# The opening stage of a four-layer kernel: from two loop turns to one written-out sequence

## Chip, cores and metric

One core of one Trainium2 chip. The metric is the device time of one execution in microseconds (us); before, three runs had a median of 1081.44 us (1080.5 to 1084.77).

## The reference, cut to what matters

The kernel computes four sub-layers over x of shape (16, 256, 128): a Mamba-2 block with a memory pool, a mixture of eight experts plus a shared one, a 16-head attention, and a second mixture of experts, each with a residual sum and a layer norm. The change touches only what the Mamba block needs of every token ahead of its scan:

```python
xn = x * rsqrt(mean(x * x, axis=-1, keepdims=True) + EPS) * norm_w
zxbcdt = xn @ in_w.T
dt = zxbcdt[..., D_INNER + CONV_DIM:]                    # 4 heads
dt = jax.nn.softplus(dt + dt_bias)
dA = exp(dt * -exp(A_log))                               # its running sums in time are what the scan needs
```

## The kernel before, in words

The program is a sequence of blocks; between blocks all engines meet at a barrier (`released`, and the end of each `nc.Block`). The first block is `prepare` (lines 92 to 316), the second `mamba` (337), then for each of two layers a token stage `ffn_tokens` (885) and the experts. Within a block each engine runs its own written list, and semaphores order the engines.

The 4096 tokens lie as 32 tiles of 128 tokens (`X`, 128 partitions x 32 x 128). `prepare` does this:

- **SP queue** (135 to 141), one hardware queue, in this order: all constants `C` (841 KB: identity, triangles, the selector pattern and so on), the first half of x (1 MiB, rows of 512 bytes), all Mamba weights `W` (1411 KB), the second half of x, the router weights `F`, then the first layer's expert weights (`load_experts`).
- **VectorE** (161 to 210): casts of constants; `SEL`, the selector, 96 x 8192 (167); for each half of x squares, their sums and the scaling of the mean (169 to 175); between the halves the weights are scaled (180 to 189); copies of two small products of weights (194 to 198), which TensorE makes (283 to 290). Then a loop of two turns: four units of four tiles are scaled by the reciprocal root (205), and four copies take the raw time steps out of PSUM (208).
- **GpSimd** (145 to 156): zeroes `Z`, sets `POWER`, raises the mean squares to the power -1/2 for each half (150), and in the loop copies each evacuated unit into the kept transposes `XNT` (156).
- **TensorE** (279 to 306): the small products; in each turn 16 transposes (four units, 297), then 16 matmuls of a transposed tile with the four time-step columns (304), each in two passes.
- **ScalarE** (260 to 275): in the loop it evacuates a transposed unit to `XNS`, times the norm weight (266); then the exponentials and the logarithm of the softplus.
- **The tail** (214 to 256): softplus in single VectorE operations (217 to 225), the products with A, three matmuls that cumulate over time (308 to 310), a split of the sums into three bf16 parts that add up to the fp32 value, in 20 operations on 32 columns each (236 and 244), four transposes of the parts (314), and copies to `CUMT` and its negative (253, 254).

Every copy of time steps and every transpose waits for its buffer: four PSUM banks for transposes, four for time steps. The token stage in front of the experts (963: transposes of a unit; 953: four matmuls a unit, of two passes each, with the eight router columns; 945: ScalarE's evacuation into `XNT`) has the same form as the new sequence.

Of the kernel before, what the change touches and what calls it, by code (L numbers as in the profile page):

```python
# [6 lines left out]
BF16 = mybir.dt.bfloat16  # L7
F16 = mybir.dt.float16
ALU = mybir.AluOpType
# [3 lines left out]
P = 128  # L13
B, T, D = 16, 256, 128
NT = B * T // P
TT = T // P
# [75 lines left out]
def prepare(nc, sb, ps, sem, dram, k):  # L92

    XN4 = sb("XN4", [P, 4, 4, D])
    XNS = sb("XNS", [P, 4, 4 * P])
    SQ = sb("SQ", [P, NT // 2, D])
# [6 lines left out]
    CUM = sb("CUM", [P, TT, B * MH])  # L103
    PARTS = sb("PARTS", [P, SLOTS, TT, 96], BF16)
# [3 lines left out]
    s_c, s_wa = sem("const_loaded"), sem("wa_loaded")  # L108
    s_x = [sem(f"x_loaded{half}") for half in range(2)]
    s_pow, s_zt, s_f = sem("power_set"), sem("zero_tile"), sem("zeros_stored")  # L110
    s_idb = sem("bf16_consts")
    s_mk, s_mkc = sem("mk"), sem("mk_copied")
    s_prod, s_prodc = sem("products"), sem("products_copied")
    s_link = sem("dve_links")
    lanes, turns = range(4), UNITS // 4
    s_ms, s_rs = sem("mean_square"), sem("rstd")
    s_xn = [sem(f"xn{p}") for p in lanes]
    s_tr = [sem(f"xn_transposed{p}") for p in lanes]
    s_ev = [sem(f"xn_evacuated{p}") for p in lanes]
    s_cp = [sem(f"xn_kept{p}") for p in lanes]  # L120
    s_dt = [sem(f"dt_raw{p}") for p in lanes]
    s_dtc = [sem(f"dt_copied{p}") for p in lanes]
    s_sp = sem("softplus_act")
    s_abs = sem("abs_done")
    s_spd = sem("softplus_dve")
    s_cum = sem("cumulated")
    s_parts = sem("parts_split")
    s_cumt = sem("parts_transposed")
    s_done = sem("parts_kept")

    X, C, W = k.X, k.C, k.W
    with nc.Block() as block:
        @block.sync
        def _(sp):
            sp.dma_start(C[:], dram["const"]).then_inc(s_c, 16)
            sp.dma_start(X[:, 0:16], dram["x"][0:8].rearrange("b (t p) d -> p (b t) d", p=P)).then_inc(s_x[0], 16)
            sp.dma_start(W[:], dram["wa"]).then_inc(s_wa, 16)
            sp.dma_start(X[:, 16:32], dram["x"][8:16].rearrange("b (t p) d -> p (b t) d", p=P)).then_inc(s_x[1], 16)
            sp.dma_start(k.F[:], dram["wf"]).then_inc(s_f, 16)
            load_experts(sp, dram, k, 0)  # L140
            sp.wait_ge(s_f, 16)

        @block.gpsimd
        def _(pool):
            nc.gpsimd.memset(k.Z[:], 0.0).then_inc(s_zt, 1)
            nc.gpsimd.memset(k.POWER[:], -0.5).then_inc(s_pow, 1)
            pool.wait_ge(s_pow, 1)
            for half in range(2):
                pool.wait_ge(s_ms, half + 1)
                nc.gpsimd.tensor_tensor(RS[:, 16 * half:16 * half + 16], MS[:, 16 * half:16 * half + 16],  # L150
                                        k.POWER[:], ALU.pow).then_inc(s_rs, 1)
            ahead(pool, s_cp)
            with pool.Fori(0, turns) as j:
                for p in lanes:
                    pool.wait_ge(s_ev[p], j + 2)
                    nc.gpsimd.tensor_copy(k.XNT[:, bass.ds((turns * p + j) * 512, 512)], XNS[:, p]).then_inc(s_cp[p], 1)

        @block.vector
        def _(dve):
            link = Links(dve, s_link)  # L160
            dve.wait_ge(s_c, 16)
            nc.vector.tensor_copy(IDB[:], k.c("ident"))
# [4 lines left out]
            link(nc.vector.tensor_copy(k.SEL[:], k.c("sel")[0:96].unsqueeze(2).broadcast_to((96, TURNS * MH, T))))  # L167

            def mean_squares(half):
# [2054 lines left out]
```

## Time and profile before

| | us |
|---|---|
| three runs, median | 1081.44 |
| the profiled execution | 1082.48 |
| its span, first to last instruction | 1080.7 |
| TensorE matmul busy | 874.0 (81%) |
| VectorE busy | 720.7 (67%) |
| ScalarE busy | 503.8 (47%) |
| GpSimd busy | 482.3 (45%) |

The profile is of one execution. Times in its timeline count from the span's start. A row of the timeline gives start, duration, engine, line of the kernel, operation and tiles, the number of instructions merged, and in brackets the idle time of the engine before it with what ended that. PE is TensorE, DVE VectorE, ACT ScalarE, POOL GpSimd. The clock column is the granted TensorE clock as a share of 2.4 GHz (0.50 is 1.2 GHz). Busy shares are averages over stages with different limits, so a change to one stage is read from that stage's own rows.

### The profile page before, as it was taken

What the parts mean: (1) busy time and instruction counts of PE and PEld (TensorE: products, weight loads), DVE (VectorE), ACT (ScalarE), POOL (GpSimd) and SP (SyncE); (2) the same over time, 40 slices, a digit from 0 to 9 for tenths busy, and PEclk for the clock granted to TensorE, in tenths of its full rate; (3) what the DMA queues carried; (4) which work ended last, traced back from release to release, by engine and by line L of the source; (5) the groups of instructions that cost most, each with busy time, mean ns of one, the idle gap of its engine ahead of it and who ended that gap; (6) DMA issues with size and microseconds to landing.
All of it is one profiled execution on the core that took longest, in us unless ns stands there. A gap on an engine that the chain in (4) does not pass through costs nothing. (4 is left out here: it accounts for less than half of the span.)

```text
span 1080.7 us, 25341 instructions
## 1 busy us (share of the span) xinstructions
PE 874.0 (81%) x8753; PEld 714.6 (66%) x8753; DVE 720.7 (67%) x1949; ACT 503.8 (47%) x1052; POOL 482.3 (45%) x674
## 2 busy tenths in 40 slices
PE   1779999999998689894468888888886977999950
PEld 0667888888885579794245555555554967999950
DVE  6358988989885664464587777777761265566545
ACT  0344544554452122461663666666664211566624
POOL 3102211222112337464464676667521067777763
PEclk9879999999996689897685999999998588999985
DMA  8060000000000011333372323322200012333515
GB/s 299 0 294 2 1 0 0 0 0 0 0 0 0 1 32 52 84 90 105 53 205 48 61 51 51 58 60 49 49 3 2 1 43 71 91 99 102 172 49 154
DMA packets 61593, 65.73 MB, mean 61 GB/s; under 512 B 12240, under 2 KB 53200, under 8 KB 60448
## 3 DMA queue, kind: packets, MB, share of 16 engines
q1 hardware_dynamic: 48544, 44.13, 15.5%
q0 software_dynamic: 12960, 20.37, 7.1%
q8 instruction: 60, 0.98, 0.4%
q14 instruction: 29, 0.24, 0.1%
HBM read 27.41 MB, written 24.03 MB: 48 GB/s over the span
## 5 line engine op out<-in xcount | busy, mean ns | idle before, releaser
L1746 DVE TENSOR_REDUCE attention_MXA<-ps 128x4 f32<-128x1024 f32 x128 | 154.9, 1223 | 48.9 <-PE ps L1898 48.5
L1813 ACT ACTIVATE XNT<-ps 128x512 f32<-128x512 f32 x256 | 140.7, 596 | 78.8 <-PE ps L1901 77.3
L1093 POOL DMA_INDIRECT by_token<-experts_ZS,experts_ID x117 | 112.9, 965 | 52.2 <-DVE experts_ZS L1227 33.3
L1087 POOL DMA_INDIRECT sorted<-experts_ZS,POS x96 | 93.9, 978 | 90.8 <-DVE POS L1165 62.1
L1365 PE MATMUL ps<-experts_XGT,experts_WC 128*128 128x128 f32 x936 | 125.2, 278 | 0.2 <-DVE experts_XGT L1214 0.2
L1577 POOL DMA_DIRECT2D ROWS<-QK x192 | 108.0, 566 | 36.3 <-POOLq L1440 8.9
L1365 PEld LDWEIGHTS ps<-experts_XGT,experts_WC 128*128 128x128 f32 x936 | 115.4, 194 | 0.5 <-DVE experts_XGT L1214 0.5
L1889 PE MATMUL ps<-ROWS 50*128 50x256 bf16 x512 | 106.3, 288 | 11.0 <-DMA ROWS<-QK 7.6
L1893 PE MATMUL ps<-ROWS 53*128 53x256 bf16 x512 | 102.4, 278 | 0.7 <-ACT XNT L1813 0.5
L1898 PE MATMUL ps<-SI,DL 64*128 64x64 bf16 x1024 | 98.3, 196 | 0.0
L1901 PE MATMUL ps<-SI,DL 64*128 64x64 bf16 x1024 | 94.7, 191 | 0.0
L1898 PEld LDWEIGHTS ps<-SI,DL 64*128 64x128 bf16 x1024 | 86.9, 100 | 5.9
L1901 PEld LDWEIGHTS ps<-SI,DL 64*128 64x128 bf16 x1024 | 83.9, 97 | 3.3
L435 POOL TENSOR_TENSOR mamba_YSQ<-mamba_YSQ 128x256 f32<-128x256 f32 x16 | 11.8, 735 | 165.3 <-ACT mamba_YSQ L663 165.2
L1927 PE MATMUL ps<-XNT,attention_VSA 128*9 128x256 f32 x1024 | 69.0, 388 | 18.1 <-DVE attention_YAA L1754 16.9
L1889 PEld LDWEIGHTS ps<-ROWS 50*128 50x128 bf16 x512 | 47.7, 96 | 47.5 <-issue 18.5
L1300 ACT ACTIVATE experts_SG<-ps 128x256 f32<-128x256 f32 x117 | 44.9, 383 | 70.1 <-PE ps L1365 67.7
L1227 DVE COPY experts_ZS<-ps 128x128 f32<-128x128 f32 x117 | 34.2, 292 | 62.0 <-PE ps L1373 58.9
L1294 ACT ACTIVATE experts_WC<-W 128x512 f32 x117 | 72.3, 623 | 5.0 <-issue 4.5
L1373 PE MATMUL ps<-WD,experts_HG 128*128 x468 | 71.3, 276 | 1.1 <-DVE experts_HG L1219 1.1
L1325 PE MATMUL ps<-XNT,W 128*128 128x256 f32 x256 | 68.7, 417 | 1.3 <-PEq L908 1.3
L1373 PEld LDWEIGHTS ps<-WD,experts_HG 128*128 128x128 f32 x468 | 61.5, 192 | 1.5 <-issue 1.5
(296 smaller groups left out, 2182.1 us busy)
## 6 DMA issues: line engine op xcount, KB each, us to landing
sorted<-Z SPq DMA_DIRECT2D x3, 2580.0 KB, 15.2
experts_XG<-sorted SPq DMA_DIRECT2D x117, 64.5 KB, 1.8
ROWS<-QK SPq DMA_DIRECT2D x192, 32.0 KB
ROWS<-QK POOLq DMA_DIRECT2D x192, 32.0 KB, 8.2
W<-w SPq DMA_DIRECT2D x2, 2304.0 KB, 13.4
experts_ZS<-by_token SPq DMA_DIRECT2D x6, 512.0 KB, 5.4
WD<-wd SPq DMA_DIRECT2D x2, 1152.0 KB, 17.4
by_token<-experts_ZS,experts_ID POOLq DMA_INDIRECT x117, 2.3
```

The source lines that it names most:

```text
L1087: nc.gpsimd.indirect_dma_start(out=xs[c], out_offset=bass.IndirectOffsetOnAxis(ap=k.POS[:, c, n:n + 1], axis=0), in_=ZS[c][:, n], in_offse ...
L1093: nc.gpsimd.indirect_dma_start(out=ys[c], out_offset=bass.IndirectOffsetOnAxis(ap=ID[:, g:g + 1], axis=0), in_=OG[:, g % RING, 0:D], in_of ...
L1294: nc.scalar.activation(WC[:, g % KEPT_W], W1[:, bass.ds(one, 1), :].rearrange("p a f -> p (a f)"), ACT.Copy).then_inc(s_wc, 1)
L1365: last = nc.tensor.matmul(bank(p, i * P, i * P + P), WC[:, g % KEPT_W, i * P:i * P + P], XGT[:, p], start=True, stop=True)
L1373: last = nc.tensor.matmul(bank(p, 2 * P, 3 * P), HG[:, p, f * P:f * P + P], WD[:, bass.ds(one, 1), f].rearrange("p a f -> p (a f)"), start ...
L1577: engine.dma_start(k.RW[r:r + AD, i, p, :, at], k.QK[64 * hh:64 * hh + 64, i, PAIRS[c][i], cols]).then_inc(s, 16)
L1746: nc.vector.tensor_reduce(MX[:, p].rearrange("p t (b a) -> p b t a", b=2)[:, :, :, m], ps[:, 1024 * (m % 2):1024 * (m % 2) + 1024].rearran ...
L1813: nc.scalar.activation(PR[:, h // 4 % 2, other % 4], bank(1, h), ACT.Exp, scale=BASE[other % 2]).then_inc(s_ex, 1)
L1889: nc.tensor.matmul(o1, k.RW[r1, 0, p1, i1 // 2, x1 * T + t * P:x1 * T + t * P + P], k.RW[r1, 1, p1, i1 // 2, x1 * T:x1 * T + T], start=Tru ...
L1893: nc.tensor.matmul(o2, k.RW[r2, 1, p2, h2 // 2, x2 * T + t * P:x2 * T + t * P + P], k.RW[r2, 0, p2, h2 // 2, x2 * T:x2 * T + T], start=Tru ...
L1898: last1 = nc.tensor.matmul(o1[:, at:at + HROWS], k.DL[d1, 0, m], k.SI[d1, i1 // 2], start=False, stop=(m == 1))
L1901: last2 = nc.tensor.matmul(o2[:, at:at + HROWS], k.DL[d2, 1, m], k.SI[d2, h2 // 2], start=False, stop=(m == 1))
```

## The change

All of it is in `prepare`, and in one constant. Loads: x comes in four quarters, the first at the head of the queue, then the identity alone, then only the time-step weights and the norm weight (five columns), three more quarters, and the rest of the constants and weights behind. Squares move from VectorE to ScalarE, one quarter at a time; VectorE sums them. The loop of two turns becomes one written sequence of eight units: VectorE scales unit by unit, TensorE transposes unit u + 1 ahead of the time-step matmuls of unit u, ScalarE evacuates into `XNT` directly, and the matmuls read it there (`XNS` and GpSimd's copies go). The casts of constants, the selector and the weight scaling stand behind the scalings on VectorE. The small products follow the last time step. The parts are split on all 128 columns at once (three casts, two subtractions), which needs another order of the columns, so the selector's pattern is changed too. Lines that only rename semaphores, and old lines that are printed above, are left out.

```diff

 def prepare(nc, sb, ps, sem, dram, k):

-    XN4 = sb("XN4", [P, 4, 4, D])
-    XNS = sb("XNS", [P, 4, 4 * P])
-    SQ = sb("SQ", [P, NT // 2, D])
+    SLOT4, QUARTERS, Q = 4, 4, NT // 4
+    XN4 = sb("XN4", [P, SLOT4, 4, D])
+    SQ = sb("SQ", [P, SLOTS, Q, D])
...
+    CUM = sb("CUM", [P, TT * SLOTS, 32])
+    SPLIT = sb("SPLIT", [P, TT * SLOTS, 96], BF16)
...
+    few = slice(WA["dtw"][0], WA["normw"][1])
+
+    def quarter(t, q):
+        return t[:, Q * q:Q * q + Q]
+
+    def turned_bank(u, a=0, z=512):
+        return ps[:, 512 * (u % SLOT4) + a:512 * (u % SLOT4) + z]
+
+    def dt_bank(u, t=0, n=4):
+        at = 512 * (SLOT4 + u % SLOT4) + MH * t
+        return ps[:, at:at + MH * n]
+
     with nc.Block() as block:
         @block.sync
         def _(sp):
-            sp.dma_start(C[:], dram["const"]).then_inc(s_c, 16)
-            sp.dma_start(X[:, 0:16], dram["x"][0:8].rearrange("b (t p) d -> p (b t) d", p=P)).then_inc(s_x[0], 16)
-            sp.dma_start(W[:], dram["wa"]).then_inc(s_wa, 16)
-            sp.dma_start(X[:, 16:32], dram["x"][8:16].rearrange("b (t p) d -> p (b t) d", p=P)).then_inc(s_x[1], 16)
+            sp.dma_start(X[:, 0:Q], dram["x"][0:4].rearrange("b (t p) d -> p (b t) d", p=P)).then_inc(s_x[0], 16)
+            sp.dma_start(k.c("ident"), dram["const"][:, 0:P]).then_inc(s_id, 16)
+            sp.dma_start(W[:, few], dram["wa"][:, few]).then_inc(s_few, 16)
+            for q in range(1, QUARTERS):
+                sp.dma_start(quarter(X, q), dram["x"][4 * q:4 * q + 4].rearrange("b (t p) d -> p (b t) d", p=P)
+                             ).then_inc(s_x[q], 16)
+            sp.dma_start(C[:, P:CONST_W], dram["const"][:, P:CONST_W]).then_inc(s_c, 16)
+            sp.dma_start(W[:, 0:few.start], dram["wa"][:, 0:few.start]).then_inc(s_wa, 16)
+            sp.dma_start(W[:, few.stop:WA_W], dram["wa"][:, few.stop:WA_W]).then_inc(s_wa, 16)
             sp.dma_start(k.F[:], dram["wf"]).then_inc(s_f, 16)
             load_experts(sp, dram, k, 0)
             sp.wait_ge(s_f, 16)
...
         @block.gpsimd
         def _(pool):
+            nc.gpsimd.memset(k.POWER[:], -0.5).then_inc(s_pow, 1)
             nc.gpsimd.memset(k.Z[:], 0.0).then_inc(s_zt, 1)
-            nc.gpsimd.memset(k.POWER[:], -0.5).then_inc(s_pow, 1)
             pool.wait_ge(s_pow, 1)
...
+            for q in range(QUARTERS):
+                pool.wait_ge(s_ms, q + 1)
+                nc.gpsimd.tensor_tensor(quarter(RS, q), quarter(MS, q), k.POWER[:, 0:Q], ALU.pow).then_inc(s_rs, 1)
...
         @block.vector
         def _(dve):
             link = Links(dve, s_link)
+
+            def mean_square(q):
+                dve.wait_ge(s_sq, q + 1)
+                link(nc.vector.tensor_reduce(quarter(MS, q), SQ[:, q % SLOTS], AX_X, ALU.add))
+                nc.vector.tensor_scalar(quarter(MS, q), quarter(MS, q), 1.0 / D, EPS, ALU.mult, ALU.add).then_inc(s_ms, 1)
+
+            def scaled(u):
+                dve.wait_ge(s_rs, u // 2 + 1)
+                if u >= SLOT4:
+                    dve.wait_ge(s_tr, u - SLOT4 + 1)
+                nc.vector.tensor_tensor(XN4[:, u % SLOT4], X[:, 4 * u:4 * u + 4, :], spread(RS[:, 4 * u:4 * u + 4], D),
+                                        ALU.mult).then_inc(s_xn, 1)
+
+            def dt_copied(u):
+                dve.wait_ge(s_dt, u + 1)
+                nc.vector.tensor_copy(DTR[:, 4 * u:4 * u + 4, :], dt_bank(u).rearrange("p (t h) -> p t h", h=MH)
+                                      ).then_inc(s_dtc, 1)
+
+            mean_square(0)
+            mean_square(1)
+            scaled(0)
+            scaled(1)
+            mean_square(2)
+            scaled(2)
+            scaled(3)
+            mean_square(3)
+            for u in range(4, UNITS):
+                scaled(u)
+            dt_copied(0)
             dve.wait_ge(s_c, 16)
+            dve.wait_ge(s_id, 16)
             nc.vector.tensor_copy(IDB[:], k.c("ident"))
             nc.vector.tensor_copy(k.LATER[:], k.c("later"))
             link(nc.vector.tensor_copy(k.TID[:], k.c("tid")))
             dve.wait_ge(s_zt, 1)
             nc.vector.tensor_copy(k.Z[:].bitcast(U32)[:, :, D], k.TID[:, NT:NT + TILES])
-            link(nc.vector.tensor_copy(k.SEL[:], k.c("sel")[0:96].unsqueeze(2).broadcast_to((96, TURNS * MH, T))))
...
+            dt_copied(1)
+            nc.vector.tensor_copy(k.SEL[:], k.c("sel")[0:96].unsqueeze(2).broadcast_to((96, TURNS * MH, T)))
+            for u in range(2, 4):
+                dt_copied(u)
+            dve.wait_ge(s_wa, 32)
...
+            last.then_inc(s_w, 1)
+            for u in range(4, UNITS):
+                dt_copied(u)
+
+            dve.wait_ge(s_dtc, UNITS)
             nc.vector.tensor_tensor(RAW[:], DTR[:], k.w("dtb").unsqueeze(1).broadcast_to((P, NT, MH)),
                                     ALU.add).then_inc(s_spd, 1)
+            dve.wait_ge(s_mk, 1)
+            nc.vector.tensor_copy(MK[:], ps[0:64, 1024:1152])
+            nc.vector.tensor_copy(VWT[:], ps[:, 1536:1664]).then_inc(s_mkc, 1)
             dve.wait_ge(s_sp, 2)
             nc.vector.tensor_scalar(U[:], E[:], 1.0, None, ALU.add).then_inc(s_spd, 1)
             dve.wait_ge(s_spd, 2)
...
             nc.vector.tensor_copy(LA2[:], LA[:].rearrange("p (b t) h -> p t b h", t=TT)).then_inc(s_spd, 1)
+            dve.wait_ge(s_prod, 1)
+            nc.vector.tensor_copy(k.AT[:], ps[:, 2048:2176])
+            nc.vector.tensor_copy(k.VV[:], ps[:, 2560:2816])
             dve.wait_ge(s_cum, 1)
-            link(nc.vector.tensor_copy(CUM[:], ps[:, 0:TT * B * MH].rearrange("p (t c) -> p t c", t=TT)))
+            link(nc.vector.tensor_copy(CUM[:], ps[:, 0:TT * B * MH].rearrange("p (g c) -> p g c", c=32)))
             for part in range(3):
-                for t in range(TT):
-                    for h2 in range(SLOTS):
-                        last = nc.vector.tensor_copy(
-                            PARTS[:, h2, t].rearrange("p (b c h) -> p b c h", c=3, h=MH)[:, :, part, :],
-                            CUM[:, t, h2 * 32:h2 * 32 + 32].rearrange("p (b h) -> p b h", h=MH))
+                split = SPLIT[:, :, 32 * part:32 * part + 32]
+                last = nc.vector.tensor_copy(split, CUM[:])
...
                     link(last)
...
+                    link(nc.vector.tensor_tensor(CUM[:], CUM[:], split, ALU.subtract))
+            last.then_inc(s_parts, 1)
             dve.wait_ge(s_cumt, 1)
...
         @block.scalar
         def _(act):
+            def squares(q):
+                act.wait_ge(s_x[q], 16)
+                if q >= SLOTS:
+                    act.wait_ge(s_ms, q - SLOTS + 1)
+                nc.scalar.activation(SQ[:, q % SLOTS], quarter(X, q), ACT.Square).then_inc(s_sq, 1)
+
+            def kept(u):
+                act.wait_ge(s_tr, u + 1)
+                nc.scalar.activation(k.XNT[:, 512 * u:512 * u + 512], turned_bank(u), ACT.Copy,
+                                     scale=k.w("normw")).then_inc(s_ev, 1)
+
+            for q in range(QUARTERS):
+                squares(q)
+            act.wait_ge(s_few, 16)
+            for u in range(UNITS):
+                kept(u)
+            act.wait_ge(s_wa, 32)
+            nc.scalar.activation(k.w("alog"), k.w("alog"), ACT.Exp).then_inc(s_sp, 1)
             act.wait_ge(s_spd, 1)
-            nc.scalar.activation(k.w("alog"), k.w("alog"), ACT.Exp).then_inc(s_sp, 1)
             nc.scalar.activation(E[:], RAW[:], ACT.Abs).then_inc(s_abs, 1)
...
         @block.tensor
         def _(pe):
...
+            def turned(u):
+                pe.wait_ge(s_xn, u + 1)
+                if u >= SLOT4:
+                    pe.wait_ge(s_ev, u - SLOT4 + 1)
+                for t in range(4):
+                    last = nc.tensor.transpose(turned_bank(u, P * t, P * t + P), XN4[:, u % SLOT4, t, :], k.c("ident"))
+                last.then_inc(s_tr, 1)
+
+            def dt_raw(u):
+                pe.wait_ge(s_ev, u + 1)
+                if u >= SLOT4:
+                    pe.wait_ge(s_dtc, u - SLOT4 + 1)
+                for t in range(4):
+                    at = 512 * u + P * t
+                    last = nc.tensor.matmul(dt_bank(u, t, 1), k.XNT[:, at:at + P], k.w("dtw"), start=True, stop=True)
+                last.then_inc(s_dt, 1)
+
+            pe.wait_ge(s_id, 16)
+            turned(0)
+            pe.wait_ge(s_few, 16)
+            for u in range(UNITS):
+                if u + 1 < UNITS:
+                    turned(u + 1)
+                dt_raw(u)
+
+            pe.wait_ge(s_wa, 32)
+            pe.wait_ge(s_ev, UNITS)
             nc.tensor.matmul(ps[0:64, 1024:1152], k.w("kwt")[0:64], k.w("summ")[0:64], start=True, stop=True)
             nc.tensor.matmul(ps[:, 1536:1664], k.w("vwt")[0:64], k.w("summ")[0:64], start=True,
                              stop=True).then_inc(s_mk, 1)
-            pe.wait_ge(s_mkc, 2)
+            pe.wait_ge(s_dtc, UNITS)
+            pe.wait_ge(s_mkc, 1)
...
             pe.wait_ge(s_spd, 3)
+            pe.wait_ge(s_c, 16)
...
             pe.wait_ge(s_parts, 1)
             for h2 in range(SLOTS):
                 for t in range(TT):
-                    last = nc.tensor.transpose(psb[0:96, h2 * 1024 + t * P:h2 * 1024 + t * P + P], PARTS[:, h2, t],
-                                               IDB[:])
+                    last = nc.tensor.transpose(psb[0:96, h2 * 1024 + t * P:h2 * 1024 + t * P + P],
+                                               SPLIT[:, t * SLOTS + h2], IDB[:])
             last.then_inc(s_cumt, 1)
...
     r = np.arange(TURNS * 12)[:, None]
-    put("sel", ((r // 12 == np.arange(TURNS * MH)[None] // MH) & (r % MH == np.arange(TURNS * MH)[None] % MH)) * 1.0)
+    put("sel", (r % (TURNS * MH) == np.arange(TURNS * MH)[None]) * 1.0)
```

## Rows read from the trace of the kernel before

**Rows 1.** Table by stage (stretch and length in us; TensorE matmuls, weight loads, VectorE, ScalarE, GpSimd busy; clock; DMA).
```profile
26.00:38.00 12.00, 10.30 (x48) 10.17 (x48) 3.06 (x8) 3.70 (x5) 2.33 (x4) 1.00 0.00 0
38.00:47.00 9.00, 7.40 (x48) 7.29 (x48) 3.30 (x9) 3.70 (x5) 2.35 (x4) 0.99 0.00 0
47.00:58.00 11.00, 2.20 (x10) 1.80 (x10) 6.90 (x36) 2.31 (x5) 0.00 (x0) 0.50 0.00 1
```

**Rows 2.** Timeline, the two waits for loads (start, us, engine line operation, idle before).
```profile
5.21 0.23 DVE L162 CAST IDB<-C 128x128 bf16<-128x128 f32 x1 [5.21 <-DMA C<-const]
...
17.67 2.29 DVE L173 TENSOR_TENSOR prepare_SQ<-X 128x2048 f32<-128x2048 f32 x1 [0.47 <-DMA X<-x]
```

**Rows 3.** Timeline, 0 to 31 us, ahead of and into the first turn.
```profile
0.72 4.40 POOL L145 MEMSET Z<- 128x5160 f32 x1 [0.29 <-POOLq L2216]
...
5.80 4.42 DVE L167 CAST SEL<-C 96x8192 bf16<-96x8192 f32 x1
...
12.58 2.29 DVE L174 TENSOR_REDUCE prepare_MS<-prepare_SQ 128x16 f32<-128x2048 f32 x1
...
15.23 2.91 POOL L150 TENSOR_TENSOR prepare_RS<-prepare_MS,POWER 128x16 f32<-128x16 f32 x1 [10.06 <-DVE prepare_MS L175]
...
26.69 2.50 DVE L205 TENSOR_TENSOR prepare_XN<-X,prepare_RS 128x512 f32 x4 [1.17 <-issue]
...
27.52 3.67 PE L297 MATMUL ps<-C,prepare_XN 128*128 128x128 f32 x16 [2.66 <-DVE prepare_XN L205]
```

**Rows 4.** Timeline, the time-step matmuls of the two turns.
```profile
30.98 6.84 PE L304 MATMUL ps<-W,prepare_XNS 128*128 128x4 f32 x32
...
42.79 3.94 PE L304 MATMUL ps<-W,prepare_XNS 128*128 128x4 f32 x32
```

**Rows 5.** Timeline, the tail, 47 to 58 us.
```profile
48.37 1.28 ACT L275 ACT_TABLE_LOAD   x1
48.38 0.23 DVE L217 TENSOR_SCALAR prepare_U<-prepare_E 128x128 f32<-128x128 f32 x1 [0.87 <-ACT prepare_E L273]
...
53.71 0.44 DVE L236 CAST prepare_PARTS<-prepare_CUM 128x32 bf16<-128x32 f32 x4
...
55.72 0.44 DVE L236 CAST prepare_PARTS<-prepare_CUM 128x32 bf16<-128x32 f32 x4
...
57.51 0.28 DVE L254 TENSOR_SCALAR NCUMT<-ps 96x256 bf16<-96x256 bf16 x1
```

**Rows 6.** Table by stretch, the loads at the start (last column GB/s).
```profile
1.70:5.20 3.50, 0.00 (x0) 0.00 (x0) 0.00 (x0) 0.00 (x0) 3.46 (x2) 1.00 0.88 289
5.20:10.00 4.80, 0.00 (x0) 0.00 (x0) 4.76 (x5) 0.00 (x0) 0.00 (x0) 1.00 1.03 331
```

**Rows 7.** Groups of ScalarE (busy, mean ns), then a stretch of GpSimd's timeline.
```profile
L655 ACT ACTIVATE mamba_EX<-ps 128x768 f32<-128x768 f32 x32 | 25.9, 810 | 17.1 <-PE ps L774 16.3
...
358.51 6.80 POOL L915 TENSOR_TENSOR ffn_tokens_VAR<-ffn_tokens_VAR,POWER 128x8 f32<-128x8 f32 x4 [2.64 <-DVE ffn_tokens_VAR L922]
```

**Rows 8.** The second token stage: table by stretch, then two neighbours of its timeline.
```profile
836.70:856.80 20.10, 20.07 (x96) 19.75 (x96) 0.29 (x1) 4.78 (x8) 0.00 (x0) 0.50 0.00 1
...
842.66 1.09 PE L963 MATMUL ps<-C,X 128*128 128x128 f32 x4
843.54 1.72 PE L953 MATMUL ps<-F,XNT 128*128 128x8 f32 x8
845.11 1.09 PE L963 MATMUL ps<-C,X 128*128 128x128 f32 x4
```

**Rows 9.** Timeline, the first two product matmuls.
```profile
17.34 0.65 PE L283 MATMUL ps<-W 64*64 64x128 f32 x2 [17.34 <-DVE W L189]
...
17.93 0.79 PE L284 MATMUL ps<-W 64*128 64x128 f32 x2
```

**Rows 10.** Table by stretch, the start of the Mamba stage.
```profile
62.00:67.00 5.00, 5.00 (x13) 3.94 (x12) 1.76 (x4) 3.31 (x5) 0.00 (x0) 0.50 1.07 457
67.00:72.00 5.00, 5.00 (x24) 4.37 (x24) 3.97 (x9) 3.06 (x8) 0.00 (x0) 0.97 0.93 396
```

More of the change, by code:

```diff
@@ L102, in prepare @@
     LA2 = sb("LA2", [P, TT, B, MH])
-    CUM = sb("CUM", [P, TT, B * MH])
-    PARTS = sb("PARTS", [P, SLOTS, TT, 96], BF16)
+    CUM = sb("CUM", [P, TT * SLOTS, 32])
+    SPLIT = sb("SPLIT", [P, TT * SLOTS, 96], BF16)
     IDB = k.IDB
     psb = ps[:].bitcast(BF16)
[L108 to L112, printed above, removed]
@@ L113, in prepare @@
-    s_prod, s_prodc = sem("products"), sem("products_copied")
-    s_link = sem("dve_links")
[L115 to L129, printed above, removed]
-    X, C, W = k.X, k.C, k.W
+    s_id, s_few = sem("ident_loaded"), sem("few_weights_loaded")
+    s_c, s_wa, s_f = sem("const_loaded"), sem("wa_loaded"), sem("router_loaded")
+    s_x = [sem(f"x_loaded{q}") for q in range(QUARTERS)]
+    s_pow, s_zt = sem("power_set"), sem("zero_tile")
+    s_sq, s_ms, s_rs, s_xn, s_tr, s_ev, s_dt, s_dtc = (sem(n) for n in (
+        "squares", "mean_square", "rstd", "xn", "xn_transposed", "xn_kept", "dt_raw", "dt_copied"))
@@ L259, in _ @@
         def _(act):
-            ahead(act, s_ev)
-            with act.Fori(0, turns) as j:
-                for p in lanes:
-                    act.wait_ge(s_tr[p], j + 2)
-                    act.wait_ge(s_cp[p], j + 1)
-                    act.wait_ge(s_dt[p], j + 1)
-                    nc.scalar.activation(XNS[:, p], ps[:, 512 * p:512 * p + 512], ACT.Copy,
-                                         scale=k.w("normw")).then_inc(s_ev[p], 1)
-            act.wait_ge(s_wa, 16)
+            def squares(q):
[14 more added lines that the diff above has]
+            nc.scalar.activation(k.w("alog"), k.w("alog"), ACT.Exp).then_inc(s_sp, 1)
             act.wait_ge(s_spd, 1)
-            nc.scalar.activation(k.w("alog"), k.w("alog"), ACT.Exp).then_inc(s_sp, 1)
             nc.scalar.activation(E[:], RAW[:], ACT.Abs).then_inc(s_abs, 1)
@@ L290, in _ @@
             nc.tensor.matmul(ps[:, 2688:2816], VWT[:], k.w("g2"), start=True, stop=True).then_inc(s_prod, 1)
-            ahead(pe, s_tr + s_dt)
-            with pe.Fori(0, turns) as j:
-                for p in lanes:
-                    pe.wait_ge(s_xn[p], j + 2)
-                    pe.wait_ge(s_ev[p], j + 1)
-                    for t in range(4):
-                        last = nc.tensor.transpose(ps[:, 512 * p + 128 * t:512 * p + 128 * t + 128], XN4[:, p, t, :],
-                                                   k.c("ident"))
-                    last.then_inc(s_tr[p], 1)
-                for p in lanes:
-                    pe.wait_ge(s_ev[p], j + 2)
-                    pe.wait_ge(s_dtc[p], j + 1)
-                    for t in range(4):
-                        last = nc.tensor.matmul(ps[:, 2048 + 512 * p + 4 * t:2052 + 512 * p + 4 * t],
-                                                XNS[:, p, P * t:P * t + P], k.w("dtw"), start=True, stop=True)
-                    last.then_inc(s_dt[p], 1)
             pe.wait_ge(s_spd, 3)
+            pe.wait_ge(s_c, 16)
             nc.tensor.matmul(ps[:, 0:64], k.c("tri"), LA2[:, 0], start=True, stop=True)
```

55 lines of the change are left out of this document (3 added, 52 removed).

## The prediction

> **What bounds the kernel now.** I read the table by stage first, then the opening 60 us in order of time. The kernel begins with the prepare stage, one program block that ends near 58 us, and nothing of the Mamba stage runs beside it, so this stage is a pure prefix. What shortens it, shortens the whole. In [rows 1] no engine is busy through all of it: TensorE works in the two loop turns (10.30 of 12 us and 7.40 of 9 us) and hardly in the last 11 us, where VectorE has 6.90 us of many short operations.
>
> In order of time there are three parts. *Front, 0 to 27.5 us*: VectorE waits 5.21 us for the constants, which were loaded first [rows 2], and is then a chain by itself: the selector cast of 4.42 us, the squares and sums of each half of x (2.29 us each), the weight scaling, the second half (the second half of x lands at 17.67 us [rows 2]), products. The first normalized tile starts at 26.69 us and the first transpose at 27.52 us [rows 3]. The squares and sums needed the first half of x only; the selector stood in front of them for nothing. *Middle, 27.52 to 46.73 us*: two turns of 16 transposes and 16 time-step matmuls (two passes each), back to back within a turn; the last pass ends at 42.79 + 3.94 = 46.73 us [rows 4]. *Tail, 46.73 to 57.79 us* (57.51 + 0.28 [rows 5]): softplus, cumulated sums, the split into three bf16 parts, four transposes, copies. That is 11.06 us of dependent small work.
>
> **The loads.** The first bytes move at about 1.7 us; the 841 KB of constants have landed at 5.21 us, and after that the queue moves 331 GB/s [rows 2, 6]. In the new order the first quarter of x (512 KB) is in front. In proportion to the constants it lands at 1.7 + 3.5 x 512/841 = 3.8 us; at the latest, since it is smaller, at 5.2. I take 4.4, as a load of x hands the queue more and shorter rows. Each further quarter takes 0.524 MB at 331 GB/s = 1.6 us; between the first two stand 64 KB of identity (0.2 us) and a load of five columns, rows of 20 bytes. No row shows one like it: it has as many rows as the identity and an eighth of those of a quarter, so between 0 and a quarter's 1.6 us; I take 0.3, near the identity. Quarters land at 4.4, 6.5, 8.1 and 9.7 us. The other loads stay behind them in the one SP queue and are needed only from about 18 us (by the same rate the constants have landed at some 12 us, the weights at some 17).
> The Trainium skill (DMA: Bandwidth & Descriptors, section Bandwidth) speaks against this part: it wants transfers of 1 MiB and more, and gives 138 GB/s for one of 64 KB. By that the identity alone would cost 0.3 us more and the quarters in front some 0.5 us each, an estimate from that page, and the sum would be about 1.5 us worse. The row from 5.2 to 10 us, most of it a half of x in the same rows of 512 bytes, shows the queue's full 331 GB/s [rows 6], so I go by the rows.
>
> **The new front.** Square on ScalarE over 1024 columns: 768 columns of a simple activation take 0.81 us [rows 7], so between 0.81 and twice that, and 1.05 by the share of columns. The table load does not come behind the wait if the wait is the activation's only one: before the logarithm it was done while the engine still waited for U (48.37 us, U ends at 48.61) [rows 5]. So 0; if it comes behind the load of x, 1.28 us. Squares of quarter 0: 4.45 to 5.5. The sum is half of 2.29 us plus start, 1.25; from the start of a whole sum to the power on GpSimd it was 15.23 - 12.58 = 2.65 us [rows 3], so for half the columns 1.55: power at 7.1 us. GpSimd's 4.40 us of zeroing, now behind the memset of POWER, has ended at about 5.1 us [rows 3] and is covered; if x came sooner it would cost up to 1 us. The power of 8 columns is 6.80/4 = 1.70 us [rows 7]: done at 8.8. Meanwhile VectorE must do quarter 1's sum, which its order puts ahead of the first scaling: squares to 7.55, sum to 8.8, 9.0 with the scaling of the mean. The first scaled tile starts at 9.0, and from such a start to the first transpose it was 27.52 - 26.69 = 0.83 us [rows 3]: **first transpose at 9.8 us**, between 9.0 and 11.2 by the ends above.
>
> **The new middle.** One unit is four transposes and four matmuls, alternating over eight units, with ScalarE evacuating straight into the kept tile. This kernel has the same mixture elsewhere: in the token stage in front of the second experts eight units take 20.10 us at granted clock 0.50 (1.2 GHz), 0.88 us of transposes and 1.57 us of matmul pitch in each, TensorE without a gap [rows 8]. So the last time step is ready at 9.8 + 20.1 = **29.9 us instead of 46.73: 16.8 us saved**. The supply covers this: scaling pitch is 2.50/4 = 0.62 us a unit [rows 3]; with sums of 1.25 and powers of 1.70 us in the written order the fourth power ends near 16.5 us and the last tile near 17.7; TensorE wants that one at 25.4. On VectorE the constants, the selector (4.42 us, 18.7 to 23.1) and the weight scaling (under 17.34 - 14.87 = 2.5 us [rows 3, 9], to some 25.8) now lie beside TensorE. Behind the selector waits the third copy of time steps, which TensorE needs for its seventh matmul group at 9.8 + 1.8 + 6 x 2.45 = 26.3: 3 us of cover. If that cover were gone, each us would be paid. GpSimd's copies to the kept tile and the restart between the turns vanish; what they cost is in the difference already.
>
> **The new tail.** (a) The two small products' first matmuls now follow the last time step: they took 18.72 - 17.34 = 1.38 us [rows 9], then VectorE copies two results of 128 columns, 0.45 us at U's 0.23 each [rows 5], before it may go on to U. So U starts 1.9 us after the last matmul; before it was 48.38 - 46.73 = 1.65 [rows 4, 5]: 0.25 us lost. (b) The remaining product matmuls and their copies fall into waits of the other engine: nothing; at most 0.7 us of copies if not. (c) The exponential of A leaves the chain, but (a) is later than what it shortens: nothing. (d) The split went from 53.71 to 56.16 us in 20 operations [rows 5]; five on 128 columns at 0.23 (as U) to 0.28 us (as the last copy) and some 0.04 of link make 1.45, between 1.2 and 1.8: 1.0 us saved. Tail: 0.75 us saved, stage end near 40.3.
>
> **Sum.** 16.8 + 0.75 = 17.5 us. The profiled execution took 1082.48 us (span 1080.7), 1.04 above the median of 1081.44; 1082.5 - 17.5 = 1065.0, and by the median **1064**. Everything behind the stage is unchanged: the expert weights, last in the queue of 8.1 MB, have landed at some 26 us by the rate of [rows 6], before the new end, and the selector's new pattern changes values, not shapes.
>
> **Rivals.**
> *A, 72%, the forecast:* TensorE at 1.2 GHz bounds the middle. For it: [rows 8]; and in [rows 4] the first turn's 32 passes took 6.84 us against 3.94 in the second, though the clock column says 1.00 and 0.99 there [rows 1]. Its pace, 0.21 us a pass, is that of the 0.50 stretch, so I go by the pace. Own range 1061 to 1068.
> *B, 10%, TensorE gets faster inside the stretch.* In the second turn it did [rows 4]. At that pace a matmul group takes 0.98 us, TensorE follows its supply, and VectorE, with the selector, the scaling and four copies behind it, is ready at some 26.5 us instead of 30.1; U, too, waits 0.4 less. About 4 us more, 1060. Against it: 20 dense microseconds of this mixture at 0.50 [rows 8]. The Trainium skill (TensorE: Matmul & The Clock Gate, section Why this matters for your kernels) has dense, uninterrupted work bring the full clock; by that rule B would be the likeliest, and this case's rows do not bear it out for this mixture.
> *C, 10%, the quarters do not land one by one.* If the engines mix the queued loads, the first quarter lands with the fourth, near 9.7 us, and the front shifts by 5.3: 1069. Against it: the constants had landed at 5.21 while x and the weights were already queued [rows 2].
> *D, 3%, slower.* The Mamba stage starts at half clock: 0.50 up to 67 us, then 0.97 [rows 10]. It will start 17.5 us earlier, with another history of TensorE. If the rise fails there, every two microseconds of TensorE-bound work lose one; it eats the gain from 35 us on, and 50 us would make 1064 + 25 = 1089. For it: the rise isn't certain [rows 8]; against: this is the very work after which it rose within 6 us.
> *E, 5%, no change that counts.* C and the bad ends of the other terms together (5.3, 1.4 for the first transpose, 0.9 in the tail) leave 10 us, 1074; less is left only if a wait that I don't see goes on top, so half of this chance goes to no change.
>
> **The numbers.** A gain or a loss counts over 0.5%, 5.4 us, about what a measurement of this kernel tells from nothing. A, B and C lie below 1076: with half of E, 0.94 faster, 0.03 same, 0.03 slower. The range takes A with its ends, most of B, and C: 1059 to 1070.
>
> **What would show it.** Right: first transpose near 10 us; eight units at 2.45 us with no idle TensorE; selector cast inside that stretch; last time-step copy near 30 us; U 1.9 us behind the last matmul; five split operations in 1.5 us; last copy near 40 us and the Mamba stage, moved as a whole, of unchanged length. Wrong: a gap in TensorE between units, ended by a copy of time steps (the selector's cover gone) or by a power on GpSimd; first transpose behind 12 us; the Mamba stage longer.

## The result and the profile after

The changed kernel took 1064.18 us, the median of four runs (1062.18 to 1066.57), against 1083.11 us for the kernel before in the same comparison (four runs, 1080.5 to 1085.03). The ratio is 0.9822, with a 95% interval of 0.9802 to 0.9842: 18.9 us saved, between 17.1 and 21.4. The profiled execution took 1064.26 us with a span of 1062.4.

The timeline of the changed kernel, from the loads to the second unit (start, duration, engine, line, operation, in brackets the idle time before and what ended it):

```profile
0.72 1.28 ACT L263 ACT_TABLE_LOAD   x1 [0.72 <-PEq L2232]
...
5.08 1.06 ACT L263 ACTIVATE prepare_SQ<-X 128x1024 f32<-128x1024 f32 x1 [3.08 <-DMA X<-x]
...
7.25 1.06 ACT L263 ACTIVATE prepare_SQ<-X 128x1024 f32<-128x1024 f32 x1 [1.11 <-DMA X<-x]
...
7.75 1.65 POOL L155 TENSOR_TENSOR prepare_RS<-prepare_MS,POWER 128x8 f32<-128x8 f32 x1 [2.58 <-DVE prepare_MS L164]
...
9.12 1.06 ACT L263 ACTIVATE prepare_SQ<-X 128x1024 f32<-128x1024 f32 x1 [0.81 <-DMA X<-x]
...
9.68 1.29 DVE L170 TENSOR_TENSOR prepare_XN<-X,prepare_RS 128x512 f32<-128x512 f32 x2
9.85 2.01 POOL L155 TENSOR_TENSOR prepare_RS<-prepare_MS,POWER 128x8 f32<-128x8 f32 x1 [0.45 <-DVE prepare_MS L164]
...
10.51 1.94 PE L291 MATMUL ps<-C,prepare_XN 128*128 128x128 f32 x8 [10.51 <-DVE prepare_XN L170]
10.78 1.06 ACT L263 ACTIVATE prepare_SQ<-X 128x1024 f32<-128x1024 f32 x1 [0.60 <-DMA X<-x]
...
11.74 1.43 ACT L267 ACTIVATE XNT<-ps,W 128x512 f32<-128x512 f32 x2
...
12.46 1.78 PEld L300 LDWEIGHTS ps<-W,XNT 128*128 128x128 f32 x8 [0.42 <-ACT XNT L267]
...
16.64 1.09 PE L291 MATMUL ps<-C,prepare_XN 128*128 128x128 f32 x4
...
17.53 1.71 PE L300 MATMUL ps<-W,XNT 128*128 128x4 f32 x8
...
19.10 1.09 PE L291 MATMUL ps<-C,prepare_XN 128*128 128x128 f32 x4
...
19.21 4.41 DVE L197 CAST SEL<-C 96x8192 bf16<-96x8192 f32 x1
...
27.34 3.41 PE L300 MATMUL ps<-W,XNT 128*128 128x4 f32 x16
...
32.54 0.21 DVE L223 TENSOR_SCALAR prepare_U<-prepare_E 128x128 f32<-128x128 f32 x1
...
37.85 0.23 DVE L244 CAST prepare_SPLIT<-prepare_CUM 128x128 bf16<-128x128 f32 x1
...
39.03 0.23 DVE L244 CAST prepare_SPLIT<-prepare_CUM 128x128 bf16<-128x128 f32 x1
...
40.61 0.28 DVE L253 TENSOR_SCALAR NCUMT<-ps 96x256 bf16<-96x256 bf16 x1
```

Read it from the top. Each square starts as soon as its quarter of x has landed (its bracket names the DMA), so the quarters landed at 5.08, 7.25, 9.12 and 10.78 us. The first transpose starts at 10.51 us where it was 27.52 [rows 3]. From then on TensorE waits once, 0.42 us in front of the first time-step matmuls (the bracket stands on their weight loads, PEld); after it the units follow each other at 19.10 - 16.64 = 2.46 us, and the selector cast, which stood in front of everything before [rows 3], lies beside them. The last pass ends at 27.34 + 3.41 = 30.75 us (46.73 before), U starts 1.79 us later, the split takes 39.03 + 0.23 - 37.85 = 1.41 us, and the last copy ends at 40.89 us, 16.9 us before that of [rows 5].

Behind the stage the saving drifts. The first token stage's power on GpSimd, at 358.51 us before [rows 7], and the first transposes of the second token stage, at 836.70 us before (where the stretch of [rows 8] begins), are here:

```profile
342.47 6.81 POOL L931 TENSOR_TENSOR ffn_tokens_VAR<-ffn_tokens_VAR,POWER 128x8 f32<-128x8 f32 x4 [2.64 <-DVE ffn_tokens_VAR L938]
...
818.07 1.94 PE L979 MATMUL ps<-C,X 128*128 128x128 f32 x8 [4.63 <-PEq L2031]
```

That is 16.0 us earlier and 18.6 us earlier. So Mamba gave back 0.9 us, and the stretch with the first experts and attention gained 2.6 us, without any edit in it. Neither is clear of what varies anyway: over the twelve profiled executions of the changed kernel and its variants below, whose program behind the stage is the same, the first of these stretches (stage end to that power) takes 300.1 to 302.3 us and the second 475.0 to 480.4 us, and the 300.7 and 478.2 us of the kernel before lie inside both. In a second profiled execution of the changed kernel (`changed_again`, below) the same two rows stand at 343.84 and 819.75 us, 14.7 and 16.9 us earlier, with a span of 1063.9 us; its stage ends at 41.66 us, 16.1 us earlier. The stage itself accounts for 16 to 17 us; where the rest of the 18.9 comes from is not shown.

### The profile page after: what moved, and what is told of

The parts are those of the page before. It is cut to its first block and busy times, and to the rows that moved or that the text cites. A ratio compares the mean times of both kernels' runs of the same rounds, so it can differ in the third digit from the quotient of the medians.

```text
span 1062.4 us, 25235 instructions
## 1 busy us (share of the span) xinstructions
PE 878.1 (83%) x8753; PEld 718.8 (68%) x8753; DVE 714.3 (67%) x1936; ACT 507.1 (48%) x1055; POOL 480.2 (45%) x668
## 5 line engine op out<-in xcount | busy, mean ns | idle before, releaser
L1943 PE MATMUL ps<-XNT,attention_VSA 128*9 128x256 f32 x1024 | 68.3, 385 | 18.2 <-DVE attention_YAA L1770 16.9
```

## The experiments

All edits are against the changed kernel, whose stage end in the profile is 40.89 us. That number is the sharper one: the changed kernel's whole time varies by some 4 us from run to run, its stage end by 0.8 us between two profiled executions (40.89 and 41.66). Where no number of runs is given, the time is of one run.

**1. Is it TensorE's pace? (`dt_twice`)** The four time-step matmuls of a unit are issued twice, the second time with the same result.

```diff
-                for t in range(4):
+                for t in [0, 1, 2, 3] * 2:
```

> Each of the 32 time-step matmuls of the changed kernel is issued twice, with the same result. Theory: TensorE at the pace of 1.2 GHz bounds the middle of the stage, and nothing else runs beside the stage, so the eight units grow by 8 x 1.57 us and the stage's end and the whole time by about 12.6 us (ratio to the kernel before about 0.994, so most of the gain is gone). Rival: the supply (VectorE's copies of time steps behind the selector, GpSimd's powers) bounds it and TensorE has room between units: less than 8 us.

1079.39 us (median of 10 runs; ratio to the kernel before 0.9967, 0.9952 to 0.9982). In its timeline the neighbours of a unit:

```profile
16.14 1.09 PE L291 MATMUL ps<-C,prepare_XN 128*128 128x128 f32 x4
17.02 3.41 PE L300 MATMUL ps<-W,XNT 128*128 128x4 f32 x16
20.30 1.09 PE L291 MATMUL ps<-C,prepare_XN 128*128 128x128 f32 x4
```

A unit takes 20.30 - 16.14 = 4.16 us, 1.71 more than in the changed kernel, and the stage ends at 54.77 us, 13.9 later: 8 x 1.71 = 13.7, and 0.2 by which the first transpose came later (10.71). The 12.6 that was expected took 1.57 us for a group of matmuls; an added group costs 1.71. Every pass added is paid in full, so TensorE bounds the stretch. How near the next bound lies, this run can't tell; experiments 6 and 8 bear on that.

**2. Is it the selector's cover? (`sel_bare`)** Selector and weight scaling behind the last time-step copy.

```diff
-            nc.vector.tensor_copy(k.SEL[:], k.c("sel")[0:96].unsqueeze(2).broadcast_to((96, TURNS * MH, T)))
             for u in range(2, 4):
                 dt_copied(u)
+            for u in range(4, UNITS):
+                dt_copied(u)
+
+            dve.wait_ge(s_dtc, UNITS)
+            nc.vector.tensor_copy(k.SEL[:], k.c("sel")[0:96].unsqueeze(2).broadcast_to((96, TURNS * MH, T)))
...
-            for u in range(4, UNITS):
-                dt_copied(u)
-
-            dve.wait_ge(s_dtc, UNITS)
```

> The selector's cast and the weight scaling of the changed kernel stand behind the last copy of time steps instead of beside TensorE. Theory: they are hidden work of 4.4 + 2.2 us, so without cover the stage ends 6.6 us later, at about 47.5 us, with TensorE's units unchanged. Rival: TensorE waited for VectorE behind the selector, then the units would also close up and the loss be clearly smaller.

1070.64 us. The selector stands at 31.58 us, behind the units, and U at 39.01; TensorE's units keep 2.45 us; the stage ends at 47.37 us, 6.5 later. Of this 0.6 us is not the selector's: the last pass ends at 31.33 us, 0.58 later, as the second quarter of x landed at 7.87 us instead of 7.25. Behind the last pass it is 5.9 us more, for 6.43 us of selector and scaling (31.58 to 38.01), as the copies of the small products no longer wait for TensorE. So 5.9 us are hidden in the changed kernel, where 6.6 were expected; that the work lies beside TensorE is as the forecast had it.

**3. The old order of loads (`loads_old`).** x still in quarters, but constants first and the Mamba weights ahead of the third quarter.

```diff
-            sp.dma_start(X[:, 0:Q], ...)
-            sp.dma_start(k.c("ident"), dram["const"][:, 0:P]).then_inc(s_id, 16)
-            sp.dma_start(W[:, few], dram["wa"][:, few]).then_inc(s_few, 16)
-            for q in range(1, QUARTERS):
+            sp.dma_start(C[:], dram["const"]).then_inc(s_c, 16)
+            for q in range(0, 2):
...
+            sp.dma_start(W[:], dram["wa"]).then_inc(s_wa, 16)
+            for q in range(2, QUARTERS):
...
```

> The loads of the changed kernel in the old order: all constants, two quarters of x, all Mamba weights, the other two quarters. Theory: the first quarter lands some 2.6 us later and TensorE works off the eight units behind it without a gap, so the first transpose is at about 13.1 us instead of 10.5, the last copy of the stage 2.6 to 3.2 us later than 40.9. Rival: the order of the loads carries most of the gain, and units 4 and 6 wait for the last quarters, which land at 16 to 18 us: 6 us and more.

1071.5 us; the stage ends at 46.36 us, 5.5 later: between the theory and its rival, so both missed the size. Its timeline says why:

```profile
12.29 1.94 PE L290 MATMUL ps<-C,prepare_XN 128*128 128x128 f32 x8 [12.29 <-DVE prepare_XN L169]
...
14.49 1.06 ACT L262 ACTIVATE prepare_SQ<-X 128x1024 f32<-128x1024 f32 x1 [4.63 <-DMA X<-x]
...
16.25 1.06 ACT L262 ACTIVATE prepare_SQ<-X 128x1024 f32<-128x1024 f32 x1 [0.71 <-DMA X<-x]
...
17.21 1.25 ACT L266 ACTIVATE XNT<-ps,W 128x512 f32<-128x512 f32 x2
...
17.94 1.87 PE L299 MATMUL ps<-W,XNT 128*128 128x4 f32 x8 [3.71 <-ACT XNT L266]
```

The first transpose is only 1.8 us later, but the evacuation of the first unit stands behind all four squares in ScalarE's list, and the last two wait for their loads. TensorE pays 3.71 us for an order, not for work. (The same thing costs the changed kernel the 0.42 us bracket.)

**4. The same loads, evacuations ahead of the late squares (`loads_old_act`).**

```diff
-            for q in range(QUARTERS):
-                squares(q)
-            act.wait_ge(s_few, 16)
-            for u in range(UNITS):
+            squares(0)
+            squares(1)
+            act.wait_ge(s_wa, 16)
+            kept(0)
+            squares(2)
+            kept(1)
+            squares(3)
+            for u in range(2, UNITS):
```

> As loads_old (the old order of loads, the rest of the change kept), but ScalarE's first two evacuations stand ahead of its squares of the third and fourth quarter. In loads_old TensorE waited 3.7 us for the first evacuation. Theory: that was ScalarE's own order, as the first evacuation stood behind the squares of the last quarter, which landed at 16.2 us; so the wait shrinks to under 1 us and the stage ends 3 us or more earlier than in loads_old (46.4). Rival: the evacuation waited for the weights (norm weight and time-step columns), which also come late there: the end stays within 1 us of loads_old.

1069.5 us, stage end 44.73 us: 1.6 us won, about half of the least that was expected. The wait named above is gone, and another one has come up:

```profile
14.21 1.87 PE L303 MATMUL ps<-W,XNT 128*128 128x4 f32 x8
...
17.28 1.29 DVE L169 TENSOR_TENSOR prepare_XN<-X,prepare_RS 128x512 f32<-128x512 f32 x2
...
18.02 1.11 PE L294 MATMUL ps<-C,prepare_XN 128*128 128x128 f32 x4 [1.94 <-DVE prepare_XN L169]
```

VectorE's list has the scaling of the third unit behind the sum of the third quarter, which waits for a load. With late loads one written order after the other becomes the bound; with the early loads of the change these orders cost little. They are not free there: besides the 0.42 us, the first scaling waits for the second quarter (see the loads, below).

**5. The split in twenty operations again (`split_20`).**

```diff
-                split = SPLIT[:, :, 32 * part:32 * part + 32]
-                last = nc.vector.tensor_copy(split, CUM[:])
+                for g in range(TT * SLOTS):
+                    last = nc.vector.tensor_copy(SPLIT[:, g, 32 * part:32 * part + 32], CUM[:, g])
...
```

(The two subtractions are cut into four in the same way.)

> The parts of the changed kernel are split in 20 operations on 32 columns again, five groups with one wait between groups, the rest as changed. Theory: the split is on the path, so from the copy of the sums to the first transpose of the parts it takes 1.0 us more (2.45 instead of 1.4), and the stage ends 1.0 us later behind its last time step. Rival: fewer, longer operations save only issue time that overlapped: under 0.4 us.

The split goes from 38.15 to 40.59 us, 2.44 instead of 1.41. From the last pass to the stage end it is 11.16 us instead of 10.14: 1.0 us, as forecast. The whole time, 1064.26 us, cannot show it.

**6. Is the pace the clock's? (`warm`)** 28 matmuls of 128x512 in bf16 on a constant tile, while TensorE would wait for x; nobody reads their result.

```diff
+            pe.wait_ge(s_warm, 1)
+            for n in range(28):
+                nc.tensor.matmul(ps[:, 3584:4096], WARM[:, 0:P], WARM[:], start=True, stop=True)
```

> 28 dense bf16 matmuls of 512 columns on a constant tile are put in front of the first transpose, while TensorE has nothing to do; their result is overwritten. Theory: TensorE's pace bounds the middle, so if the clock is up when the units begin, the first units take some 1.5 us instead of 2.45 and the stage ends up to 4 us earlier, where VectorE's selector and scaling come to bound it; if it falls back inside the mixture, 1 us per fast unit is gained. Rival: the pace of the mixture is not the clock's but the weight loads' or the evacuation's: the units stay at 2.45 us. If the clock does not rise at all the first transpose is about 2 us late.

1062.19 us; stage end 39.04 us, 1.85 earlier. TensorE's timeline:

```profile
12.61 1.06 PE L303 MATMUL ps<-W,XNT 128*128 128x4 f32 x8 [0.76 <-ACT XNT L270]
13.52 0.64 PE L294 MATMUL ps<-C,prepare_XN 128*128 128x128 f32 x4
13.99 0.95 PE L303 MATMUL ps<-W,XNT 128*128 128x4 f32 x8
14.81 1.10 PE L294 MATMUL ps<-C,prepare_XN 128*128 128x128 f32 x4
15.70 1.71 PE L303 MATMUL ps<-W,XNT 128*128 128x4 f32 x8
```

The same instructions take 0.64 and 0.95 us, and from 14.81 us on 1.10 and 1.71 again, with TensorE busy throughout. In the table by stretch (the columns of [rows 1]) the granted clock falls from 1.00 to 0.50 there, from 2.4 to 1.2 GHz:

```profile
10.50:14.80 4.30, 3.42 (x28) 3.03 (x29) 4.23 (x7) 2.82 (x4) 3.48 (x2) 1.00 1.02 424
14.80:20.00 5.20, 5.20 (x28) 5.20 (x28) 4.25 (x12) 1.46 (x3) 2.02 (x1) 0.50 1.04 440
```

So the 2.45 us of a unit are the lower of two paces, and this mixture falls back to it even from the upper one.

**7. Smaller pieces (`small_pieces`).** x in eight loads of 256 KB; squares, sums and powers unit by unit; the two product copies move from VectorE to ScalarE.

```diff
-            for q in range(QUARTERS):
-                pool.wait_ge(s_ms, q + 1)
-                nc.gpsimd.tensor_tensor(quarter(RS, q), quarter(MS, q), k.POWER[:, 0:Q], ALU.pow).then_inc(s_rs, 1)
+            for u in range(UNITS):
+                pool.wait_ge(s_ms, u + 1)
+                nc.gpsimd.tensor_tensor(four(RS, u), four(MS, u), k.POWER[:, 0:4], ALU.pow).then_inc(s_rs, 1)
...
+            act.wait_ge(s_mk, 1)
+            nc.scalar.activation(MK[:], ps[0:64, 1024:1152], ACT.Copy)
...
```

> The changed kernel with x in eight loads, squares, sums and powers for one unit at a time, ScalarE's late squares behind the first evacuations, time-step copies 0 to 3 right behind the scalings, and the two copies of the small products on ScalarE instead of VectorE. Theory: the chain load, squares, sum, power, scaling sets the first transpose and is shorter for 512 columns (0.63 + 0.65 + about 1.1 instead of 1.06 + 1.22 + 1.65 us, and an earlier landing): first transpose near 8 us, U 0.4 us sooner behind the last time step, stage end near 38.3 instead of 40.9, whole time 2.6 us below the changed kernel. Rival: the fixed price of eight loads and eight powers eats it, or units wait for their powers: no gain over the changed kernel.

1061.89 us (six runs, 1060.77 to 1063.13; ratio to the kernel before 0.9803, 0.9778 to 0.9827). The first transpose starts at 7.38 us, U 1.25 us behind the last pass, and the stage ends at 37.64 us, 3.25 earlier. To compare it with the changed kernel itself, both ran once more on one chip.

> The changed kernel once more, unaltered, beside the smaller pieces on one chip. If the 3.25 us by which the stage ended earlier with the smaller pieces stay to the end, this run's median lies some 3 us above theirs (1064 against 1061); rival: the later stages, which differ by 1 to 2 us from run to run, swallow it and the two are within 1 us.

> The smaller pieces once more, unaltered. Theory: stage end again near 37.6 us and a median some 3 us under the changed kernel's of the same call. Rival: within 1 us of it.

The changed kernel: 1064.41 us (five runs, 1062.93 to 1066.79). The smaller pieces: 1062.73 us (1060.37 to 1064.26). In the profiles the stages end at 41.66 and 38.00 us. The gain of 3.3 to 3.7 us at the stage end is there each time; of the medians it makes 1.7 us, between theory and rival, and the two sets of runs overlap. That the smaller pieces are faster to the end is likely and not settled.

**8. Smaller pieces with dense matmuls (`small_dense`).** As 7, with 20 dense bf16 matmuls of 480 columns ahead of the first unit and two between the transposes and the time steps of each, to hold the upper pace.

```diff
+            def dense(n, bank):
+                for _ in range(n):
+                    nc.tensor.matmul(ps[:, 512 * bank + 32:512 * bank + 512], WARM[:, 0:P], WARM[:, 0:480], start=True, stop=True)
```

> As small_pieces, with 20 dense bf16 matmuls of 480 columns in front of the first transpose and two more in each unit; their results are overwritten or never read. Theory: TensorE's clock sets the pace of the units and the dense matmuls hold it at 2.4 GHz, so a unit takes 1.45 + 0.4 = 1.9 us instead of 2.45 and the stage ends some 4 us earlier than in small_pieces, unless VectorE's selector and scaling bind first. Rival: the clock falls back in the mixture in spite of them, and each unit costs 2.45 + 0.8 us: the stage ends up to 6 us later.

1060.21 us (seven runs, 1058.92 to 1061.17, and one of 1070.89, which is the profiled one; ratio 0.9786, 0.9762 to 0.981). In that one the granted clock falls to 0.50 near 11 us and stays there to 33 us; a unit, dense matmuls included, then takes 3.25 us, and the stage ends at 43.44 us. What the clock did in the six others is not known; one more execution was profiled.

> The smaller pieces behind dense matmuls once more, one look at another execution. If TensorE holds the upper pace until its first units are over, units take about 1.4 to 1.6 us to start with and 2.45 later, the last pass ends before 26.5 us and the stage before 36 us. If it falls back at once as in the execution seen, units cost 3.25 us and the stage ends near 43.4 us.

1062.66 us. Two neighbours in the timeline of the execution that fell back:

```profile
10.49 1.30 PE L307 MATMUL ps<-W,XNT 128*128 128x4 f32 x8
...
13.33 1.71 PE L307 MATMUL ps<-W,XNT 128*128 128x4 f32 x8
```

and of the one that did not:

```profile
10.05 0.95 PE L307 MATMUL ps<-W,XNT 128*128 128x4 f32 x8
...
21.39 0.95 PE L307 MATMUL ps<-W,XNT 128*128 128x4 f32 x8
...
25.24 0.41 DVE L181 COPY prepare_DTR<-ps 128x16 f32<-128x16 f32 x4
...
26.69 0.23 DVE L220 TENSOR_SCALAR prepare_U<-prepare_E 128x128 f32<-128x128 f32 x1 [0.72 <-ACT prepare_E L279]
```

Here the upper pace holds to the end, the last pass ends at 22.34 us, and the stage at 35.22 us, 5.7 earlier than in the changed kernel. Now VectorE is late: four copies of time steps, held up by selector and weight scaling, run at 25.24 us, 3 us behind TensorE. Of the 5.7 us only 1.6 are left in the span of 1060.8 us. Most of the rest goes in the stretch from the first token stage's power to the second token stage, which takes 480.4 us here against 475.6 in the changed kernel's first profile, the longest of the twelve executions counted above. Which of the two courses an execution takes was not settled: the program is the same. The traces show that TensorE had idled 1.05 us ahead of its first transposes where it fell back and 0.32 us where it did not; whether that decides it was not tested.

## Why the prediction came out as it did

**The sum** was 17.5 us; the stage end measured 16.9 (16.1 in `changed_again`), the medians 18.9. The forecast of 1064 meets the median of 1064.18 partly by luck: it was worked out against 1081.44, and in the final comparison the kernel before stood 1.7 us higher, while the gain in the medians was larger than the stage's by about as much.

**The loads** were the step that missed. Forecast were landings at 4.4, 6.5, 8.1 and 9.7 us, measured 5.08, 7.25, 9.12 and 10.78: the first within its bounds, all of them 0.7 to 1.1 us late. The second is the one that counts, as VectorE's list has that quarter's sum ahead of the first scaling: the first power had ended at 7.75 + 1.65 = 9.40 us, the scaling started behind the sum, at 9.68. The second execution, `changed_again`, shows it:

```profile
4.84 1.06 ACT L263 ACTIVATE prepare_SQ<-X 128x1024 f32<-128x1024 f32 x1 [2.83 <-DMA X<-x]
...
8.01 1.06 ACT L263 ACTIVATE prepare_SQ<-X 128x1024 f32<-128x1024 f32 x1 [2.12 <-DMA X<-x]
...
11.26 1.94 PE L291 MATMUL ps<-C,prepare_XN 128*128 128x128 f32 x8 [11.26 <-DVE prepare_XN L170]
```

There the first quarter landed earlier than in the first execution, the second later, and the first transpose came later. In all six profiled executions with these loads (these two, `dt_twice`, `sel_bare`, `split_20`, `warm`) the second quarter landed between 7.25 and 8.01 us and the first transpose came 3.25 or 3.26 us behind it. The forecast went by the full 331 GB/s of [rows 6] and was 0.75 to 1.5 us early at that point. By the estimate from the Trainium skill (DMA: Bandwidth & Descriptors, section Bandwidth), 0.3 us for the identity and 0.5 for each of the two quarters, the second would land at 7.8 us. The six traces agree better with that than with the rows. Smaller transfers in front were still worth it: eight loads brought the first transpose to 7.38 us.

**The new front.** Square 1.06 us (forecast 1.05), table load at 0.72 us and not behind the wait, sum 1.22 (1.25), first power 1.65 (1.70). The first transpose came at 10.51 us instead of 9.8, and the 0.7 us are those of the second landing. Two things were not foreseen: the later powers took 2.01 us, for which VectorE once waited 0.92 us (ahead of the seventh scaling) and TensorE never, and the first evacuation stood behind the fourth square, 0.42 us of TensorE. Experiment 3 showed what that order costs when loads come later.

**The new middle** held: 30.75 - 10.51 = 20.24 us for eight units, 20.1 forecast from [rows 8], with TensorE as the bound (experiment 1) and selector and scaling hidden (experiment 2). The third copy of time steps ran at 23.54 us, 3.8 us ahead of the matmuls at 27.34; 3 us of cover was the forecast.

**The new tail** held term by term: U 1.79 us behind the last pass (1.9), split 1.41 (1.45; experiment 5 gives the difference of 1.0 us), the copies of the remaining products at 35.80 and 36.00 us, inside VectorE's wait for the sums. The stage ended at 40.89 us, 0.6 behind the forecast: 0.7 from the loads and 0.1 from the units, less 0.2 in the tail. In `changed_again` it was 1.4 behind, with the loads' share 0.75 us larger.

**The rivals.** B did not come by itself. The rule of the Trainium skill (TensorE: Matmul & The Clock Gate, section Why this matters for your kernels), by which it would have been the likeliest, does not hold for this mixture: 18 us of TensorE without a gap stayed at the lower pace, and in `warm` the mixture fell back to it from the upper one. That VectorE would bind next is borne out: with the upper pace held (`small_dense_again`) U waits for VectorE's copies. The 26.5 us worked out for VectorE was not tested: the copies end there at 25.65 us and U starts at 26.69, but in a kernel with another front and another order of these copies. C did not come: four squares start with four landings. D did not come: in the first stretches of the Mamba stage TensorE issues as before:

```profile
44.00:49.00 5.00, 4.48 (x11) 3.66 (x12) 1.01 (x3) 2.32 (x4) 0.02 (x1) 1.00 0.93 396
49.00:54.00 5.00, 5.00 (x25) 4.43 (x24) 4.62 (x11) 3.79 (x8) 0.00 (x0) 1.00 1.08 462
```

This is the changed kernel's table by stretch, in the columns of [rows 1]. Of the kernel before, the same two stretches, 17 us later, have 11 matmuls at clock 0.50 and 22 at 0.87. The clock column says 1.00 here, but 11 matmuls in the first stretch are those of the lower pace, and 25 in the second of a rise like that of before. E did not come either, and its sum was off: the bad ends take 7.6 of the 17.5 us, which leaves 9.9 and makes 1071.5, not 1074; nothing else hangs on it. As to the Mamba stage "of unchanged length": it lost 0.9 us against the one execution of before, inside the 2 us by which the same program varies.

## What to carry to other kernels

Where a stretch elsewhere in the same trace has the same mixture of instructions, its pace is the best price for a new stretch: eight units measured 20.1 us there and 20.24 here. In a hand-written order, an engine that serves two streams (squares for loads, evacuations for TensorE) should have no instruction that TensorE waits for behind one that waits for a load; what that costs is seen only when the loads come late. A gain of 1 us in a stage is read inside the stage, from a row that the edit leaves alone to the stage's end, as the whole time moves by more than that from run to run, and the loads alone moved this stage's end by 0.8.

## What was not expected of the hardware

- GpSimd's power on 128x8 took 1.65 us where it started ahead of VectorE's scaling (in `loads_old_act` at 11.37 us, the scaling at 11.44) and 2.01 us where a scaling was already running (9.85 against 9.68 above). The Trainium skill (GPSIMD Engine Reference, section Key points) has the two engines share their interfaces to the on-chip memory, with contention where VectorE reads two inputs from there, as the scaling does. The trace agrees where the scaling was first, with 0.36 us; where the power was first, two scalings ran beside 1.29 us of it and it still took 1.65. Nothing was run to separate that cause.
- The clock column showed 1.00 in stretches whose passes ran at the lower pace (11 matmuls in 5 us, above; 1.71 us for eight passes from 17 to 27 us). In the execution of `small_dense` that fell back the same 1.71 us stand beside 0.50. At the start of a trace the pace of a known instruction is the safer reading.
- The upper pace held by dense matmuls is no property of the program: of two profiled executions of `small_dense`'s kernel one kept it through all eight units, and one lost it in the first.
